# Conditioning stage: token sums in the gate's layout, a diagonal picked step by step, small work moved between engines

## What was changed

Token sums: now a 128x128 block of x is the stationary operand and ones (one column) streams, eight such matmuls per block of 128 channels into the gate's layout at once; the copies through ScalarE and the one-column products go, and the sums no longer wait for the adaptive scale to leave two PSUM banks. The diagonal is picked one row at a time behind the shuffle of the next step. The mixing products stand ahead of the gate's products in TensorE's order. From GpSimd to ScalarE go the fourfold copy of resp_w and the last two products of the conditioning vector, from VectorE to ScalarE the copy of the transposed U and V. The load of image 3 is issued ahead of a weight load, the sigmoid of the safety score comes earlier, and the sine's arguments take ten VectorE instructions after the angle in place of fourteen.

```diff
+        eye_col = p_st[0:2 * R, 8 * R:9 * R]
...
             load_x(2)
+            load_x(3)
             load_w(4)
-            load_x(3)
...
-            for q in range(4):
-                pool.tensor_copy(rw4[:, :, q * R:(q + 1) * R], rw[:, :, :]).then_inc(rw4_set, 1)
...
             def sum_x(b):
                 pe.wait_ge(x_in[b % 2], 16 * (b // 2 + 1))
-                if b < 2:
-                    pe.wait_ge(ada_out, 2)
-                else:
-                    pe.wait_ge(sum_set, b - 1)
-                for t in range(NQT):
-                    last = pe.matmul(p_row[b % 2][0:1, :], ones[:, 0:1], xin[:, b % 2, t, :], start=t == 0, stop=t == NQT - 1)
+                for c in range(KC):
+                    for t in range(NQT):
+                        last = pe.matmul(p_small[:, c * B + b:c * B + b + 1], xin[:, b % 2, t, c * P:(c + 1) * P], ones[:, 0:1],
+                                         start=t == 0, stop=t == NQT - 1)
                 last.then_inc(sum_ps, 1)
-
-            def pool_x(b):
-                pe.wait_ge(sum_set, b + 1)
-                for c in range(KC):
-                    last = pe.matmul(p_small[:, c * B + b:c * B + b + 1], sums[0:1, b, c * P:(c + 1) * P], ones[0:1, 0:1],
...
-            sum_x(0)
-            for b in range(1, B):
+            for b in range(B):
                 sum_x(b)
-                pool_x(b - 1)
-            pool_x(B - 1)
+            pe.wait_ge(mixt_set, 1)
+            pe.wait_ge(uvt_set, 1)
+            pe.matmul(p_gmix, gram[R:2 * R, :], mixt[R:2 * R, :], start=True, stop=True).then_inc(gmix_ps, 1)
...
             pe.wait_ge(pooled_set, 1)
             pe.wait_ge(w1t_set, 1)
             for c in range(KC):
                 last = pe.matmul(p_small[:, 32:32 + B], w1t[:, c, :], pooled[:, c * B:(c + 1) * B], start=c == 0, stop=c == KC - 1)
...
-            def empty_sum(b):
-                act.wait_ge(sum_ps, b + 1)
-                act.activation(sums[0:1, b, :], p_row[b % 2][0:1, :], ACT.Copy).then_inc(sum_set, 1)
...
             for i in range(R):
                 act.wait_ge(row_set, i + 1)
                 act.activation(norm[:, i:i + 1], rows[:, i, i:i + 1], ACT.Sqrt, scale=-1.0).then_inc(norm_set, 1)
+                if i == 2:
+                    act.wait_ge(rw_in, 16)
+                    act.activation(rw4[:, :, :].rearrange("p c (q r) -> p c q r", q=4),
+                                   rw[:, :, :].unsqueeze(2).to_broadcast([P, KC, 4, R]), ACT.Copy).then_inc(rw4_set, 1)
+                if i == 5:
+                    act.wait_ge(uvt_ps, 1)
+                    act.activation(uvt[:, :], p_uv[0:2 * R, :], ACT.Copy).then_inc(uvt_set, 1)
...
-                if i in SUM_AT:
-                    empty_sum(SUM_AT.index(i))
-            empty_sum(B - 1)
-            act.wait_ge(pooled_ps, B)
+            act.wait_ge(sum_ps, B)
             act.activation(pooled[:, :], p_small[:, 0:KC * B], ACT.Copy).then_inc(pooled_set, 1)
+            act.wait_ge(gate_in, 64)
+            act.activation(gate[:, 1:2], safety[:, :], ACT.Sigmoid).then_inc(gate_set, 1)
             act.wait_ge(hid_ps, 1)
...
+            act.activation(cond[:, 3 * D:3 * D + 1], gate[:, 0:1], ACT.Copy, scale=gate[:, 1:2]).then_inc(strength_set, 1)
...
+            act.activation(cond[:, 2 * D:3 * D], rbias[:, 0, :], ACT.Copy, scale=cond[:, 3 * D:3 * D + 1]).then_inc(done, 1)
...
+            def pick(i):
+                dve.tensor_tensor_reduce(picked[:, :], rows[:, i, R:2 * R], eye_col, 1.0, 0.0, ALU.mult, ALU.add,
+                                         mixt[:, i:i + 1]).then_inc(picked_set, 1)
+
             for i in range(R):
                 dve.stream_shuffle(rows[:, i, :], state, [i] * R).then_inc(row_set, 1)
+                if i:
+                    at_least(dve, picked_set, i - 1)
+                    pick(i - 1)
                 dve.wait_ge(norm_set, i + 1)
...
-                if i == 0:
-                    dve.wait_ge(uvt_ps, 1)
-                    dve.tensor_copy(uvt[:, :], p_uv[0:2 * R, :]).then_inc(uvt_set, 1)
-
-            dve.wait_ge(row_set, R)
-            link(dve.tensor_tensor(picked[:, :, :], rows[:, :, R:2 * R], eye[:, :].unsqueeze(1).to_broadcast([2 * R, R, R]), ALU.mult))
-            link(dve.tensor_reduce(mixt[:, :], picked[:, :, :], AX.X, ALU.add))
+
+            dve.wait_ge(picked_set, R - 1)
+            pick(R - 1)
+            dve.wait_ge(picked_set, R)
             dve.tensor_tensor(mixt[:, :], mixt[:, :], inv[:, :], ALU.mult).then_inc(mixt_set, 1)
```

More of the change, by code:

```diff
@@ L129, in conditioning @@
         rows = k.sb("rows", [2 * R, R, 2 * R])
-        picked = k.sb("picked", [2 * R, R, R])
+        picked = k.sb("picked", [2 * R, R])
         norm = k.sb("norm", [2 * R, R])
@@ L149, in conditioning @@
         xin = k.sb("xin", [P, 2, NQT, D])
-        sums = k.sb("sums", [1, B, D])
         pooled = k.sb("pooled", [P, KC * B])
@@ L180, in conditioning @@
         ident_set, eye_set, ones_set, rw4_set = (k.sem(n) for n in ("ident_set", "eye_set", "ones_set", "rw4_set"))
-        uvt_ps, uvt_set, gram_ps, row_set, norm_set = (k.sem(n) for n in ("uvt_ps", "uvt_set", "gram_ps", "row_set", "norm_set"))
+        uvt_ps, uvt_set, gram_ps, row_set, norm_set, picked_set = (k.sem(n) for n in ("uvt_ps", "uvt_set", "gram_ps", "row_set", "norm_set", "picked_set"))
         arg_set, emb_set, ada_ps, ada_out = (k.sem(n) for n in ("arg_set", "emb_set", "ada_ps", "ada_out"))
-        w1t_ps, w1t_set, rw_ps, rw_hi, sum_ps, sum_set = (k.sem(n) for n in ("w1t_ps", "w1t_set", "rw_ps", "rw_hi", "sum_ps", "sum_set"))
-        pooled_ps, pooled_set, hid_ps, hid_set, gate_ps, gate_set = (k.sem(n) for n in ("pooled_ps", "pooled_set", "hid_ps", "hid_set", "gate_ps", "gate_set"))
+        w1t_ps, w1t_set, rw_ps, rw_hi, sum_ps = (k.sem(n) for n in ("w1t_ps", "w1t_set", "rw_ps", "rw_hi", "sum_ps"))
+        pooled_set, hid_ps, hid_set, gate_ps, gate_set = (k.sem(n) for n in ("pooled_set", "hid_ps", "hid_set", "gate_ps", "gate_set"))
         mixt_set, gmix_ps, mixed_ps, gmix_set, mixed_set = (k.sem(n) for n in ("mixt_set", "gmix_ps", "mixed_ps", "gmix_set", "mixed_set"))
@@ L196, in conditioning @@
         p_gmix, p_vtv, p_core4 = p_w1[R:2 * R, 0:R], p_w1[0:R, R:2 * R], p_w1[0:R, 2 * R:3 * R]
-        SUM_AT = (17, 22, 27)
+        eye_col = p_st[0:2 * R, 8 * R:9 * R]
         @block.sync
@@ L248, in _ @@
             pool.wait_ge(ones_set, 1)
-            pool.wait_ge(rw_in, 16)
-            for q in range(4):
-                pool.tensor_copy(rw4[:, :, q * R:(q + 1) * R], rw[:, :, :]).then_inc(rw4_set, 1)
-                pool.wait_ge(rw4_set, q + 1)
             pool.wait_ge(rb_in, 32)
@@ L265, in _ @@
                 pool.tensor_tensor(low, raw, high.bitcast(F32), ALU.subtract).then_inc(split_done, 1)
[L267 to L271, removed]
         @block.tensor
@@ L276, in sum_x @@
                 pe.wait_ge(x_in[b % 2], 16 * (b // 2 + 1))
-                if b < 2:
-                    pe.wait_ge(ada_out, 2)
-                else:
-                    pe.wait_ge(sum_set, b - 1)
-                for t in range(NQT):
-                    last = pe.matmul(p_row[b % 2][0:1, :], ones[:, 0:1], xin[:, b % 2, t, :], start=t == 0, stop=t == NQT - 1)
-                last.then_inc(sum_ps, 1)
-            def pool_x(b):
-                pe.wait_ge(sum_set, b + 1)
-                for c in range(KC):
-                    last = pe.matmul(p_small[:, c * B + b:c * B + b + 1], sums[0:1, b, c * P:(c + 1) * P], ones[0:1, 0:1],
-                                     start=True, stop=True)
-                last.then_inc(pooled_ps, 1)
+                for c in range(KC):
+                    for t in range(NQT):
+                        last = pe.matmul(p_small[:, c * B + b:c * B + b + 1], xin[:, b % 2, t, c * P:(c + 1) * P], ones[:, 0:1],
+                                         start=t == 0, stop=t == NQT - 1)
+                last.then_inc(sum_ps, 1)
             ident = keep["ident"][:, :]
@@ L314, in _ @@
             last.then_inc(w1t_ps, 1)
-            pe.wait_ge(rw4_set, 4)
+            pe.wait_ge(rw4_set, 1)
             for c in range(KC):
@@ L318, in _ @@
             last.then_inc(rw_ps, 1)
-            sum_x(0)
-            for b in range(1, B):
+            for b in range(B):
                 sum_x(b)
-                pool_x(b - 1)
-            pool_x(B - 1)
+            pe.wait_ge(mixt_set, 1)
+            pe.wait_ge(uvt_set, 1)
+            pe.matmul(p_gmix, gram[R:2 * R, :], mixt[R:2 * R, :], start=True, stop=True).then_inc(gmix_ps, 1)
+            pe.matmul(p_mixed[:, 0:R], mixt[0:R, :], uvt[0:R, 0:R], start=True, stop=True)
+            pe.transpose(p_mixed[:, R:2 * R], mixt[0:R, :], keep["ident"][0:R, 0:R]).then_inc(mixed_ps, 1)
             pe.wait_ge(pooled_set, 1)
@@ L329, in _ @@
             last.then_inc(hid_ps, 1)
[L330 to L338, removed]
             pe.wait_ge(gmix_set, 1)
@@ L345, in _ @@
```

(38 more changed lines are left out.)

## What the kernel has to compute

```python
U_o, V_o = gram_schmidt(U), gram_schmidt(V)      # 512 x 32 each, 32 steps in sequence
basis = U_o @ V_o.T
pooled = hidden_states.mean(axis=1)              # 4 x 512, over 1024 tokens
h1 = relu(pooled @ gate_w1.T + gate_b1)
base_act = sigmoid(h1 @ gate_w2.T + gate_b2)
strength = (base_act * sigmoid(safety_score))[:, None, :]
feats = (hidden_states @ basis) @ basis.T[:, :R]
x = hidden_states + strength * (feats @ resp_w.T + resp_b + safety_bias)
emb = silu(sin_emb(timestep)) @ W_ada + b_ada    # scale and shift of the layer norm
```

## Where the time went without the edit

| what | us |
|---|---|
| median of three runs (2424.44 to 2430.3) | 2426.54 |
| profiled execution, its own time | 2432.66 |
| profiled execution, span of the core | 2430.9 |
| conditioning, up to the first load of the next stage (SPq L538) | 76.44 |
| first Gram-Schmidt shuffle / last one start at | 8.88 / 62.91 |
| sums of the images: first matmul / last one ends | 31.08 / 66.04 |
| image 2: load issued / its first matmul | 40.36 / 49.69 |
| image 3: load issued / its first matmul | 47.23 / 59.08 |
| pooled sums in SBUF (ACT L391 ends) | 68.20 |
| first mixing product (PE L336) starts | 69.79 |
| conditioning vector complete (POOL L271 ends) / its store issued | 72.64 / 72.73 |
| m4 complete (DVE L468 ends) | 75.14 |

### Its profile

How to read it: one execution, slowest core, us unless ns; L and a number is a source line. 1 busy time by engine, 2 the same in 40 slices (tenths; PEclk the granted TensorE clock), 3 DMA queues, 4 the chain that set the end, 5 groups by cost and what they waited for, 6 DMA issues and landing times. The chain is left out here.

```text
span 2430.9 us, 45550 instructions
## 1 busy us (share of the span) xinstructions
PE 2279.5 (94%) x14661; PEld 1705.3 (70%) x14725; DVE 1613.2 (66%) x2869; ACT 1251.8 (51%) x2202; POOL 1169.4 (48%) x705
## 2 busy tenths in 40 slices
PE   7599989969999999999999999679999999999999
PEld 1367766747777777777777777467787787877887
DVE  5456655559999999999999999455444444444443
ACT  2133333458888888888888898332111212112121
POOL 4233323179998999899989998010101010010100
PEclk8699999979999999999999999889999999999999
DMA  6278888999999999999999997342211111022110
GB/s 233 92 264 292 302 265 284 331 360 370 346 345 379 339 344 345 382 343 345 344 366 363 345 340 288 88 122 78 64 62 42 57 35 60 26 65 65 43 35 18
DMA packets 242874, 539.06 MB, mean 222 GB/s; under 512 B 29806, under 2 KB 83054, under 8 KB 242811
## 3 DMA queue, kind: packets, MB, share of 16 engines
q1 hardware_dynamic: 232312, 525.35, 60.3%
q10 hardware_dynamic: 10498, 12.94, 1.6%
HBM read 420.73 MB, written 117.47 MB: 221 GB/s over the span
## 5 line engine op out<-in xcount | busy, mean ns | idle before, releaser
L992 POOL TENSOR_TENSOR b_bias<-b_bias,b_mask 128x1024 f32<-128x1024 f32 x448 | 946.6, 2155 | 116.3 <-DMA b_mask<-mask_scratch 74.5
L1152 DVE CUSTOM_DVE_ANT_0 b_bias<-b_p_s,b_bias 128x1024 f32<-128x1024 f32 x512 | 620.0, 1211 | 29.1 <-POOL b_bias L992 18.1
L1090 ACT ACTIVATE b_prob<-b_bias,b_negmax 128x1024 f32<-128x1024 f32 x512 | 588.4, 1149 | 91.4 <-DVE b_negmax L1152 81.2
L1029 PEld LDWEIGHTS b_p_t<-k_ident,b_prob 128*128 128x128 f32 x4096 | 476.1, 141 | 179.9 <-issue 105.0
L1029 PE MATMUL b_p_t<-k_ident,b_prob 128*128 128x128 f32 x4096 | 588.7, 277 | 1.2 <-ACT b_probt L1099 1.1
L1161 DVE COPY b_probt<-b_p_t 128x512 f32<-128x512 f32 x512 | 352.7, 689 | 65.6 <-PE b_p_t L1029 64.4
L1500 ACT ACTIVATE f_act_f<-f_p_h,f_b 128x512 f32<-128x512 f32 x128 | 87.3, 686 | 581.1 <-PE f_p_h L1413 581.1
L1010 PE MATMUL b_p_s<-b_key,b_q 128*128 128x512 f32 x1024 | 366.2, 439 | 21.2 <-DMA b_q<-q_scratch 14.4
L1361 POOL TENSOR_TENSOR f_yb<-f_y,f_b 128x512 f32<-128x512 f32 x32 | 41.3, 1290 | 716.2 <-DVE f_y L1528 707.5
L1099 ACT ACTIVATE b_probt<-b_p_t 128x512 f32<-128x512 f32 x512 | 297.8, 582 | 7.8 <-PE b_p_t L1029 7.7
L1413 PE MATMUL f_p_h<-f_ht_hi,f_w 128*128 128x512 f32 x1024 | 266.9, 403 | 22.7 <-DVE f_act_f L1568 10.5
(11 more groups left out here) (197 smaller groups left out, 2749.1 us busy)
## 6 DMA issues: line engine op xcount, KB each, us to landing
b_bias<-in_fside_Bx16xSxS SPq DMA_DIRECT2D x512, 512.0 KB, 5.9
b_key<-k_scratch SPq DMA_DIRECT2D x64, 512.0 KB, 6.1
b_q<-q_scratch SPq DMA_DIRECT2D x64, 512.0 KB, 6.9
q_scratch<-a_out_hi SPq DMA_DIRECT2D x64, 256.0 KB, 2.4
q_scratch<-a_out_lo SPq DMA_DIRECT2D x64, 256.0 KB, 2.4
k_scratch<-a_out_hi SPq DMA_DIRECT2D x64, 256.0 KB, 3.9
k_scratch<-a_out_lo SPq DMA_DIRECT2D x64, 256.0 KB, 3.4
c_xin<-in_x SPq DMA_DIRECT2D x4, 2048.0 KB, 13.5
```

Of the source, the lines that this page charges most:

```text
L992: pool.tensor_tensor(bias[:, buf, :], bias[:, buf, :], mask[:, r, :], ALU.add).then_inc(masked, 1)
L1029: last = pe.transpose(bank[:, c * P:(c + 1) * P], prob[:, j % NPROB, kc * P:(kc + 1) * P], keep["ident"][:, :])
L1090: act.activation(prob[:, j % NPROB, :], bias[:, j % NBIAS, :], ACT.Exp, bias=negmax[:, h % 2, col:col + 1], scale=-1.0, accum_out=total[:, ...
L1152: dve.tensor_tensor_reduce(bias[:, j % NBIAS, :], p_s[j % 2][:, :], bias[:, j % NBIAS, :], -1.0, NO_KEY, ALU.add, ALU.min, negmax[:, h % 2 ...
```

## Forecast, written ahead of the run

Conditioning was taken to end with two chains, TensorE's token sums and VectorE's Gram-Schmidt steps. Diagonal last, near 59 us, plus some 8.3 us puts the next stage near 67.5, 9 us earlier: 2418 us, range 2412 to 2429.

## On the chip

New time over old: 1.0032, so close to no change.

| | us |
|---|---|
| before, median of 12 runs (2422.54 to 2430.3) | 2426.07 |
| after, median of 12 runs (2430.73 to 2436.88) | 2433.77 |
| ratio after / before, with its 95% interval | 1.0032 (1.0023 to 1.0041) |
| profiled execution after: its time / the span | 2431.86 / 2430.1 |

The change makes the kernel 7.7 us slower. The two profiled spans, 2430.9 and 2430.1 us, hide this: the stages behind the barrier took 2430.9 - 76.44 = 2354.5 us in the profiled execution of before and 2430.1 - 83.51 = 2346.6 us in that of after. So the traces are compared within conditioning, and the whole only by medians of many runs.

A forecast was written before the change was run, and what follows sets the result against it.

The forecast's parts named there:

- The step that failed: Token sums on TensorE: a one-column pass costs 0.12 us at full clock, about 0.13 us at half clock; 8 us an image.
- 57 predicted: Token sums on TensorE: they start near 22 us instead of 31.08 and end near 57 us.
- The opposite case that was named: Token sums: clock halves while single columns stream, 0.26 us a pass, sums end near 82, about 2439 us; slower overall 0.11.
- the other price: Token sums on TensorE: about 0.13 us for a one-column pass at half clock, not the full 0.26 us.
- The square roots: Gram-Schmidt on VectorE: waits for a square root behind a sum's copy on ScalarE, 5.2 us over 18 steps, go.
- 59 predicted: Gram-Schmidt on VectorE: the diagonal is ready near 59 us, not 66.4.
- a pick fits wholly into VectorE's gap: Gram-Schmidt on VectorE: a pick must fit into the 0.27 us wait; 0.05 us a step allowed, 1.5 us in all.
- 67.5 predicted: End of conditioning: the next stage starts near 67.5 us, some 8.3 us after the diagonal, 9 us earlier than before.
- The order of the products: End of conditioning: some of the 9 us gain may be lost to the order of gate and mixing products; no size given.

## Review

### Why the prediction was wrong

**The main cause.** The new token sums alone make the kernel slower: put into the old kernel with nothing else of the change, they take it from 2425.24 to 2437.33 us (medians of 25 and 4 runs). They load 128 columns of x as the stationary operand and stream one column of ones, 256 times in all; during them the clock granted to TensorE falls from 1.00 to 0.50, and they take 52.1 us, from 22.84 to 74.95 us, so that the next stage starts at 83.51 us and not at 76.44. With 128 columns of ones streaming behind the same loads the clock stays at 1.00, the sums end at 52.54 us, and the kernel takes 2417.47 us, 0.9967 times the time before (0.9953 to 0.998). The changed kernel takes 2433.77 us, 1.0032 times.

**The step that failed.** The prediction held that a one-column pass costs 0.12 us at full clock and about 0.13 us at half clock, so that by its sum it hardly mattered which of the two was granted. The half-clock figure is half of 0.26 us, the price it had read for passes that load 128 columns and stream 128; the halving shares that price between load and stream. In the changed kernel a one-column pass at half clock takes 0.213 us (225 passes in 47.95 us). The load carries the price. At full clock a pass takes 0.113 us with 128 streaming columns and 0.112 us with one (23 loads in 2.65 us, the last of them 0.19). At half clock 128 streaming columns cost no more than one either, as the passes behind the 0.26 us show when they are read one by one. The first two rows are of the kernel before, the third of the one after:

```profile
72.28 0.58 PE L348 MATMUL c_p_uv<-c_core,c_uvt 32*128 32x128 f32 x1 [0.37 <-DVE c_core L460]
72.28 2.07 PE L348 MATMUL c_p_uv<-c_core,c_uvt 32*128 32x128 f32 x8 [0.37 <-DVE c_core L460]
...
22.73 2.65 PEld L268 LDWEIGHTS c_p_small<-c_ones,c_xin 128*128 128x128 f32 x23
```

The first pass shows 0.58 us and the next seven add 1.49, 0.213 us each; 0.26 us was a mean with the start of a short burst in it. So here, at either clock, the price does not depend on whether one column streams or 128, and it is 1.9 times as high at half clock. Against 0.13 us that is 256 x 0.08 us, about 21 us, near the 18 us by which the sums ended late (74.95 us, 57 predicted).

The Trainium skill, "TensorE: Matmul & The Clock Gate", section "LDWEIGHTS (loading the stationary operand)", lets a load's time go with its columns alone; its formula gives an estimate of 107 ns for 128. The full-clock passes here are near it (113 and 112 ns); those at half clock are not (213 ns), and the measurement decides.

**The opposite case that was named.** The prediction named the fall of the clock as the strongest way to the slower side, with 0.26 us a pass, sums that end near 82 us and 2439 us, and gave slower a chance of 0.11. That mechanism is what happened, with 0.213 us a pass; the error was to take the other price as likely. The 82 us do not follow from its own terms: 256 passes that all cost 0.26 us from 22 us on would end near 89 us. The trace of before had a weak hint: conditioning's last products ran at a granted clock of 0.50 though TensorE was busy for 1.72 of 2.00 us. But it had been busy for only 1.17 of the two microseconds before that, so the gaps could be blamed.

The same page's section "What's actually happening" has two clock levels, 1.2 and 2.4 GHz, set by how busy TensorE has been recently. The two levels agree with the rows here, 0.50 and 1.00. The profile's busy share does not tell which of them is granted: TensorE was busy for all of the 48 us from 27 to 75 us, at 0.50.

**What was right.** The rest of conditioning came out nearly as predicted, hidden behind the sums. The square roots no longer wait behind copies of sums on ScalarE: 18 steps take 26.8 us, not 31.99. The diagonal is ready at 57.07 us (59 predicted), because a pick fits wholly into VectorE's gap and the step stays at 1.49 us. Where the sums are short enough, the diagonal is the last to come, and the next stage starts at 65.85 us (128 columns of ones) or at 65.77 us (sums over half of the tokens), against 67.5 predicted. With all else of the change but the old sums put back, it starts at 74.56 us, 1.9 us before the old one, and the kernel takes 2426.67 us, 1.0006 times the time before (0.9992 to 1.002). So beside the old sums no more than these 1.9 us of conditioning appear, and no gain in the whole time; the rest of what the other parts are worth needs sums that end earlier.

**The order of the products.** The prediction feared that the new order of gate and mixing products would lose some of the gain. From the end of the sums to the next stage it takes 8.56 us, and took 8.46, but the two stretches ran at different clocks. With equal sums the change's order and moved small work gain 0.7 to 0.9 us there: with the old sums 7.56 us against 8.46, with the new ones 8.56 against the 9.28 us of the kernel in which only the sums are new. Most of what takes it back goes with the clock: the gate's hidden product, which stood at full clock before and took 1.05 us, now runs for 1.87 us at half clock, and VectorE waits 1.78 us for the mixing product behind it. What the order gains apart from the moved work was not tested.

### What to carry to other kernels

A sum that makes the data the stationary operand and streams a single column pays for its loads, and here it also ran at TensorE's lower clock while the profile called the engine fully busy: read the granted clock of the stretch beside the busy share. Before a price is scaled from one shape or clock to another, find out whether the load or the stream carries it, and read the price from the spacing of many passes, not from the mean of a short burst. Here more streaming columns cost nothing per pass and gave the clock back, which turned 0.3% slower into 0.3% faster; in another kernel, the granted clock has to be looked at again.

### What was not expected of the hardware

- A pass that loads 128 f32 columns takes 0.113 us with 128 streaming columns and 0.112 us with one, at a granted clock of 1.00; at 0.50 it takes 0.213 us with either.
- With one streaming column the granted clock fell between 25 and 26 us, just as in the kernel before, where TensorE was idle then, and stayed at 0.50 for 48 us of unbroken work; with 128 it stayed at 1.00 throughout the sums.
- VectorE starts a pick 0.14 us after the start of the shuffle before it, which itself shows 0.22 us (29.15 and 29.01 us): neighbouring instructions overlap in the records, and 31 of the 32 picks, each 0.17 us and 0.08 us more for reading the sum, cost the chain nothing.
